# Four changes to a graph network's attention layers: projections transposed, loads and clears reordered, one row more per half on ScalarE, one-hots in pairs of tiles

### Which function is being tuned?

```python
x = x + _L0_gnn_ref(h, W, b, src, dst)          # degree-scaled sum over edges, then @ W + b
x = x + _L1_gnn_ref(h, edge_attr_16, ...)       # a 32x32 matrix per edge, times the source's features, summed
x = x + _L2_gnn_ref(h, edge_index, 3125)        # plain sum over edges
x = x + _L3_gnn_ref(h, ...)                     # three times:
    xl = (x @ Wl).reshape(-1, H, C); xr = (x @ Wr).reshape(-1, H, C)
    e = leaky_relu(xl[src] + xr[dst], 0.2)
    logits = einsum('ehc,hc->eh', e, att)
    alpha = softmax of logits over the edges of one dst
    out = segment_sum(alpha[:, :, None] * xl[src], dst).mean(axis=1) + bias
    x = batch_norm(leaky_relu(out, 0.01) + x)   # the third layer has no leaky_relu
```

### What does the change do?

In `update_block` and at a layer's end the roles of the two operands are exchanged: the weights are stationary, and 400 columns of the sums move, eight pieces of nodes into four strips of 32 partitions times two banks; VectorE then turns the result in 32x32 blocks. At a layer's start only the four loads of `w_lr` stand before the first sources and windows; `att_z` is loaded before the second half's windows, `w_out` and `bgb` behind them, with semaphores of their own. In the second pass ScalarE makes two of each eight rows (GpSimd six), with a signal for each, and VectorE opens the one-hots two tiles at a time. The semaphores are cleared on five engines in turn. A transposed projection has NCOLS = 16 * NT5 = 400 columns.

```diff
                         dve.wait_ge(products, 1)
-                        for k, (lo, hi) in enumerate(((0, 16), (16, NT5))):
-                            got = prod[0:NP5, k, 0:D * (hi - lo)].rearrange("p (t d) -> p t d", d=D)
-                            upd = x_sb[:, lo:hi, :]
-                            if stage == 0:
-                                part = tmp[:, lo:hi, :]
-                                link(dve, dve.tensor_tensor(part, got, inorm[:, lo:hi].unsqueeze(2).to_broadcast(
-                                    [NP5, hi - lo, D]), ALU.mult))
-                                link(dve, dve.tensor_tensor(part, part, b0[:, :].unsqueeze(1).to_broadcast(
-                                    [NP5, hi - lo, D]), ALU.add))
-                                link(dve, dve.tensor_tensor(upd, upd, part, ALU.add))
-                            else:
-                                link(dve, dve.tensor_tensor(upd, upd, got, ALU.add))
+                        link(dve, dve.transpose(turned[:, :, :].rearrange("p t (b q) -> p t b q", b=2),
+                                                prod[:, :, 0:NCOLS].rearrange("p b (q t) -> p t b q", t=NT5)))
+                        got = turned[0:NP5, :, :]
+                        if stage == 0:
+                            link(dve, dve.tensor_tensor(got, got, inorm[:, :].unsqueeze(2).to_broadcast([NP5, NT5, D]),
+                                                        ALU.mult))
+                            link(dve, dve.tensor_tensor(got, got, b0[:, :].unsqueeze(1).to_broadcast([NP5, NT5, D]),
+                                                        ALU.add))
...
-                            cols = slice(t, t + NT5 * (NP5 - 1) + 1, NT5)
-                            if stage == 0:
-                                pe.matmul(got, sums[:, 0, cols], w0[:, :], start=True, stop=False)
-                                last = pe.matmul(got, sums[:, 1, cols], w0[:, :], start=False, stop=True)
-                            else:
-                                pe.matmul(got, sums[:, 0, cols], ident[0:D, 0:D], start=True, stop=False)
-                                last = pe.matmul(got, sums[:, 1, cols], ident[0:D, 0:D], start=False, stop=True)
+                        by = w0[:, :] if stage == 0 else ident[0:D, 0:D]
+                        for b in range(2):
+                            for v in range(2):
+                                for u in range(STRIPS):
+                                    last = pe.matmul(prod[D * u:D * u + D, b, 0:NCOLS], by,
+                                                     sums[:, v, NCOLS * (2 * u + b):NCOLS * (2 * u + b) + NCOLS],
+                                                     start=(v == 0), stop=(v == 1))
                         last.then_inc(products, 1)
 
...
-                    for h in range(HEADS):
-                        sp.dma_start(w_out[D * (h % 4):D * (h % 4) + D, h // 4, :], wl[:, D * h:D * h + D]
-                                     ).then_inc(s["weights"], 16)
-                    sp.dma_start(bgb[:, :, :], a["bgb"][one, :, :].to_broadcast([NP5, 3, D])
-                                 ).then_inc(s["weights"], 16)
-                    sp.wait_ge(s["att_zeroed"], 1)
-                    for h in range(HEADS):
-                        col = 32 - HEADS + h
-                        sp.dma_start(att_z[D * (h % 4):D * (h % 4) + D, h // 4, col:col + 1],
-                                     a["att"][one, h, :].rearrange("o c -> c o")).then_inc(s["weights"], 16)
...
-                    for h in range(2):
-                        far_sources(0, h)
-                        windows(0, h)
+                    far_sources(0, 0)
+                    windows(0, 0)
+                    far_sources(0, 1)
+                    sp.wait_ge(s["att_zeroed"], 1)
+                    for h in range(HEADS):
+                        col = 32 - HEADS + h
+                        sp.dma_start(att_z[D * (h % 4):D * (h % 4) + D, h // 4, col:col + 1],
+                                     a["att"][one, h, :].rearrange("o c -> c o")).then_inc(s["att_loaded"], 16)
+                    windows(0, 1)
+                    for h in range(HEADS):
+                        sp.dma_start(w_out[D * (h % 4):D * (h % 4) + D, h // 4, :], wl[:, D * h:D * h + D]
+                                     ).then_inc(s["out_loaded"], 16)
+                    sp.dma_start(bgb[:, :, :], a["bgb"][one, :, :].to_broadcast([NP5, 3, D])
+                                 ).then_inc(s["out_loaded"], 16)
...
-                    pe.wait_ge(s["weights"], 16 * (4 + 2 * HEADS + 1))
+                    pe.wait_ge(s["weights"], 16 * 4)
...
                     half(0, 0, None, (0, 1))
+                    pe.wait_ge(s["att_loaded"], 16 * HEADS)
                     half(0, 1, (0, 0), (1, 0))
...
+                    POOLED = HALF - 2
...
                                 for u in range(0, HALF, STRIPS):
-                                    for v in range(u, min(u + STRIPS, HALF - 1)):
+                                    for v in range(u, min(u + STRIPS, POOLED)):
...
-                        def last_row(j, h):
+                        def last_rows(j, h):
                             act.wait_ge(s["al_ready"], 2 * j + (h + 1))
                             act.wait_ge(loaded2[h], 16 * j + 16)
                             act.wait_ge(s["part_ready"], 16 * j + (8 * h + 8))
-                            u = HALF - 1
-                            at = 2 * HEADS * (u % STRIPS) + HEADS * (u // STRIPS)
-                            for k in range(HEADS):
-                                done = act.activation(W[:, h, u, D * k:D * k + D], xs[:, h, D * u:D * u + D], ACT.Copy,
-                                                      scale=alpha[:, h, at + k:at + k + 1])
-                            done.then_inc(s["w_act"], 1)
+                            for u in range(POOLED, HALF):
+                                at = 2 * HEADS * (u % STRIPS) + HEADS * (u // STRIPS)
+                                for k in range(HEADS):
+                                    done = act.activation(W[:, h, u, D * k:D * k + D], xs[:, h, D * u:D * u + D], ACT.Copy,
+                                                          scale=alpha[:, h, at + k:at + k + 1])
+                                done.then_inc(s["w_act"], 1)
...
                             for h in range(2):
-                                pe.wait_ge(s["hot_ready"], 2 * j + (h + 1))
                                 for u in range(HALF):
                                     tile = j * CHUNKS + (h * HALF + u)
-                                    if u < HALF - 1:
-                                        pe.wait_ge(s["w_ready"], 14 * j + (7 * h + u + 15))
+                                    if u % 2 == 0:
+                                        pe.wait_ge(s["hot_ready"], HALF * j + (STRIPS * h + u // 2 + 1))
+                                    if u < POOLED:
+                                        pe.wait_ge(s["w_ready"], 2 * POOLED * j + (POOLED * h + u + 1 + 2 * POOLED))
                                     else:
-                                        pe.wait_ge(s["w_act"], 2 * j + (h + 3))
+                                        pe.wait_ge(s["w_act"], 4 * j + (2 * h + u - POOLED + 5))
                                     pe.wait_ge(s["part_added"], tile + 5)
...
-                        def open_half(j, h):
-
-                            dve.wait_ge(s["part_ready"], 16 * j + (8 * h + 8))
+                        def open_two(j, h, u):
+                            dve.wait_ge(s["part_ready"], 16 * j + (8 * h + u + 2))
                             dve.tensor_tensor(
-                                hot[:, h, :, :], iota[:, :].unsqueeze(1).to_broadcast([P, HALF, P]),
-                                loc_full[:, bass.ds(j * CHUNKS + h * HALF, HALF)].unsqueeze(2
-                                    ).to_broadcast([P, HALF, P]),
+                                hot[:, h, u:u + 2, :], iota[:, :].unsqueeze(1).to_broadcast([P, 2, P]),
+                                loc_full[:, bass.ds(j * CHUNKS + (h * HALF + u), 2)].unsqueeze(2
+                                    ).to_broadcast([P, 2, P]),
                                 ALU.is_equal).then_inc(s["hot_ready"], 1)
 
                         def round_(j, more):
...
-                                    if ua == 0:
-                                        open_half(ja, ha)
+                                    if ua % 2 == 0:
+                                        open_two(ja, ha, ua)
...
-                        for t in range(NT5):
-                            got = prod[0:NP5, t // 16, D * (t % 16):D * (t % 16) + D]
-                            cols = slice(t, t + NT5 * (NP5 - 1) + 1, NT5)
-                            for v in range(2):
-                                for k in range(2):
-                                    last = pe.matmul(got, sums3[:, v, k, cols], w_out[:, k, :], start=(v == 0 and k == 0),
```

(65 more changed lines are left out.)

### What did one profiled run look like?

The page is one execution under the profiler, slowest core; times in us unless marked ns, Lnnn a source line. Parts: engine busy times, 40 slices in busy tenths (PEclk is TensorE's granted clock), DMA queues, the critical chain, the costliest instruction groups (busy, mean ns, idle before and its releaser), DMA issues. The chain is left out here.

```text
span 10022.0 us, 247727 instructions
## 1 busy us (share of the span) xinstructions
PE 8198.8 (82%) x70331; PEld 6041.6 (60%) x70331; DVE 7331.0 (73%) x17605; ACT 2881.4 (29%) x9379; POOL 6670.6 (67%) x7166
## 2 busy tenths in 40 slices
PE   6888886999899976699958885887886787888587
PEld 5888884776333324577735554775554675555477
DVE  7999995776899977677745557865556884555786
ACT  0222220110566640011113333423333342333342
POOL 1777775776666650177737775977776895777596
PEclk9555557999565557799979998989998997999898
DMA  1111112111333330012124441004443002444100
GB/s 10 12 12 11 12 11 56 29 29 23 80 77 77 77 103 0 7 29 29 29 63 105 108 105 40 26 20 101 105 108 82 22 26 55 106 105 108 37 26 21
DMA packets 1014626, 521.46 MB, mean 52 GB/s; under 512 B 729255, under 2 KB 959937, under 8 KB 1013536
## 3 DMA queue, kind: packets, MB, share of 16 engines
q1 hardware_dynamic: 846850, 442.02, 16.6%
q0 software_dynamic: 160544, 78.50, 6.0%
q10 hardware_dynamic: 7166, 0.08, 0.2%
HBM read 452.17 MB, written 66.85 MB: 52 GB/s over the span
## 5 line engine op out<-in xcount | busy, mean ns | idle before, releaser
L1537 POOL DMA_INDIRECT xs<-node_table,idx x2142 | 2095.9, 979 | 999.9 <-issue 663.5
L1166 POOL DMA_INDIRECT xs<-node_table,idx x1224 | 1213.5, 991 | 1024.6 <-ACT idx L1176 618.9
L1894 POOL TENSOR_TENSOR peak<-alpha,xs_again 128x256 f32<-128x256 f32 x2142 | 1520.5, 745 | 222.3 <-ACT alpha L1915 214.4
L1959 PE MATMUL acc<-peak 128*128 128x128 f32 x9792 | 1333.7, 287 | 200.4 <-DVE sums L1981 181.7
L1959 PEld LDWEIGHTS acc<-peak 128*128 128x128 f32 x9792 | 1197.7, 192 | 332.2 <-DVE sums L1981 287.0
L543 POOL DMA_INDIRECT records_by_destination<-recd_in,row_in x800 | 975.4, 1219 | 349.2 <-issue 229.1
L1614 DVE SCALAR_TENSOR_TENSOR far_masked<-far_srcb,block_of,far_found 128x128 f32<-128x128 f16 (+1 forms) x2142 | 604.4, 341 | 772.2 <-PE far_found L1689 722.5
L983 POOL DMA_INDIRECT messages_by_source<-m_msgs,m_rows x816 | 795.5, 975 | 429.2 <-issue 242.3
L1981 DVE TENSOR_TENSOR sums<-sums,acc 128x256 f32 x2448 | 890.2, 413 | 250.8 <-PE acc L1959 246.6
L1298 DVE SCALAR_TENSOR_TENSOR masked<-srcb,block_of,found 128x256 f32<-128x256 f16 (+1 forms) x1428 | 575.3, 473 | 342.5 <-PE found L1214 342.5
L905 ACT ACTIVATE m_prod<-m_yb,m_recs 128x32 f32<-128x32 f32 x3264 | 694.8, 317 | 423.6 <-DVE m_msgs L949 370.6
(11 more groups left out here) (278 smaller groups left out, 14942.6 us busy)
## 6 DMA issues: line engine op xcount, KB each, us to landing
locb<-loc_rows SPq DMA_DIRECT2D x306, 512.0 KB
xs<-node_table,idx POOLq DMA_INDIRECT x3366
m_locb<-loc_rows SPq DMA_DIRECT2D x102, 512.0 KB
xwin<-node_table SPq DMA_DIRECT2D x2448, 16.0 KB
xs_again<-gathered SPq DMA_DIRECT2D x306, 128.0 KB, 2.0
gathered<-xs SPq DMA_DIRECT2D x306, 112.0 KB
srcb<-src_rows SPq DMA_DIRECT2D x408, 64.0 KB, 2.8
far_srcb<-src_rows SPq DMA_DIRECT2D x612, 32.0 KB
```

What stands on the lines that cost most here:

```text
L1166: pool.indirect_dma_start(out=xs[:, h, D * u:D * u + D], out_offset=None, in_=htab, in_offset=bass.IndirectOffsetOnAxis(ap=idx[:, h, u:u + ...
L1537: pool.indirect_dma_start(out=xs[:, h, D * u:D * u + D], out_offset=None, in_=htab, in_offset=bass.IndirectOffsetOnAxis(ap=idx[:, h, u:u + ...
L1894: pool.tensor_tensor(W[:, h, v, :].rearrange("p (k f) -> p k f", f=D), alpha[:, h, at:at + HEADS].unsqueeze(2).to_broadcast([P, HEADS, D]) ...
L1959: last = pe.matmul(acc[:, u % 4, P * k:P * k + P], W[:, h, u, P * k:P * k + P], hot[:, h, u, :], start=True, stop=True)
```

### How long did it take before?

| what | value |
|---|---|
| time, median of 3 (lowest to highest) | 10014.47 us (10013.83 to 10015.27) |
| profiled execution: its time, its span | 10023.81 us, 10022.0 us |
| busy: TensorE, weight loads, VectorE | 8198.8, 6041.6, 7331.0 us |
| busy: ScalarE, GpSimd | 2881.4, 6670.6 us |
| mean granted TensorE clock over the execution | 0.831 |
| second pass: GpSimd's products (L1894), 2142 of them, shortest / median / longest | 606 / 612 / 1602 ns |
| second pass: GpSimd's products beside the two one-hots of the round from 6360 us, longest | 1514 and 1593 ns |
| second pass: alpha copy (L1915) of one round and of the next start at | 6351.34 and 6361.34 us |
| second pass: eight products of ScalarE (L1926) | 1.79 us |
| layer start: issues of w_out, bgb and att_z on the DMA queue | 4.69, 0.27, 3.81 us |

### Did it help?

Run time went down by 1.4%.

The changed kernel took 9876.14 us (median of 4 runs, 9874.24 to 9879.40), the kernel before 10014.15 us beside it: a ratio of 0.9861 with a 95% interval of 0.9846 to 0.9876, so 138 us or 1.4% faster. The profiled execution went from 10022.0 to 9872.0 us.

| stage | before, us | after, us | sum of differences |
|---|---|---|---|
| start to the first layer (three updates in it) | 5142.7 | 5087.9 | -54.8 |
| layer start to the first add, layers 1, 2, 3 | 1041.3, 1048.0, 1045.0 | 1042.1, 1041.9, 1045.4 | -4.9 |
| second pass, layers 1, 2, 3 | 509.3, 509.3, 509.6 | 520.1, 523.1, 519.4 | +34.4 |
| projection to the next layer or the end | 70.3, 69.9, 76.6 | 28.5, 28.4, 35.2 | -124.7 |

A forecast was written before the change was run, and what follows sets the result against it. The prediction took GpSimd to bound the attention layer's second pass; second pass 107, projections 159, loads 20 and clears 6 us sum to 292 us saved, giving 9720 us, range 9640 to 9810 us.

The forecast's parts named there:

- 107 us of it were expected to go: Second pass: a round falls from 10.0 to 9.3 us, 0.7 times 153 rounds, about 107 us saved.
- one-hots in eight small pieces let the adds through: Second pass, VectorE: small one-hots remove most of TensorE's waits, GpSimd's stalls stay about the same; round taken as 9.3 us.
- The rival named as the strongest: Second pass: each small one-hot stalls GpSimd 0.9 us, eight per round; round near 14.5 us, time about 10520 us; slower 0.02.
- The rival of strips that don't overlap: Transposed projections: without overlapping strips they give almost nothing, time about 9880 us; no chance of its own given.
- GpSimd twelve products: Second pass: GpSimd keeps twelve of fourteen products a round, so 10.0 less 1.2 is 8.8 us.
- 9.3 us a round that was predicted: Second pass: round length taken for the changed kernel, in place of 10.0 us.
- The prediction's floor: Second pass: TensorE, busy 402.6 us in 46 rounds, needs 9.0 us a round with its turn.
- ScalarE, put at 8.3 us a round: Second pass: ScalarE, doubled to 32 small products of 0.22 us plus copies, needs about 8.3 us a round.
- The projections: Layer ends and updates: transposed, 36 and 17 us saved, three times each, about 159 us.
- the term of the layer's projection: Layer's end: 47 us becomes 10 us at half clock, plus about 1 us for the turn; 36 us saved.
- The loads: Layer's start: moving back later-needed loads, 8.8 us ahead of the first one-hot's, gives about 7 us a layer, 20 us.
- The clears: Semaphore clears on five engines give perhaps 2 us a layer, 6 us in all.

### Why was the prediction right and wrong?

The direction was right, the size was not: 9720 us was predicted (9640 to 9810 us), 9876 us was measured, 138 us less than before. The main cause of that gain is the transposed projections, which alone took 175 us off (10021 to 9846 us). Part of it was lost again in the second pass: 107 us of it were expected to go, and in the trace it became 34 us longer, because its one-hots were cut into pairs of tiles. With whole one-hots again, and all else as changed, the kernel took 9810 us instead of 9876 us, and each layer's second pass 18 us less.

- The step that failed: "one-hots in eight small pieces let the adds through, which should remove most of TensorE's waits, while their stalls of GpSimd stay about the same in total". The waits were not removed. TensorE's matmuls waited for adds 0.6 us a round instead of 1.2 us, but the weight loads before them 1.8 us instead of 1.9 us, and its busy time for the same work rose from 8.7 to 9.5 us a round. What was left out was VectorE itself, the third party, which had no term in the sum: not its 8.4 us of busy time in a round of 10 us (428 us busy in 508 us), and not that it can be the one that waits. A one-hot of two tiles took 0.74 us beside a GpSimd product and 0.41 us without; with GpSimd's products left out all of them took 0.41 to 0.43 us and the round 8.99 us. Eight per round take 5.1 us instead of the 2.9 us of two whole ones, and with about 6.0 us of adds (250.2 us in 41.4 rounds; the two overlap a little) VectorE was full, with 0.35 us idle a round of 10.2 us.
- Behind that measurement stands a rule: the Trainium skill, "SBUF — State Buffer", "SBUF: two separate sides" and "Who interferes with whom", says that VectorE and GpSimd have a shared pair of ports, taken by whichever starts first and kept for the whole instruction, and that a VectorE instruction with two inputs in SBUF meets a GpSimd one that reads SBUF. The trace agrees, with the numbers above, and also in what doesn't wait: the adds, which take one input from PSUM, have medians of 407 to 412 ns in all four combinations of one-hots in pairs or whole and one or two rows.
- The rival named as the strongest, that each small one-hot would stall GpSimd by 0.9 us, did not come about. GpSimd's products became shorter on average, 0.708 us against 0.746 us, and the longest fell from 1602 to 904 ns. More of the price of the meetings was paid by the other engine. The rival of strips that don't overlap was given about 9880 us, which is all but the measured time; that is coincidence, as the strips did overlap.
- "GpSimd twelve products": giving a row to ScalarE, together with the small one-hots, was priced at 0.7 us a round. With whole one-hots it brought 29 us, 0.19 us a round, since TensorE then stood 1.4 us a round behind adds that waited for a one-hot of 1.39 us. The 9.3 us a round that was predicted could be had, but with a size that was not in the change: with four tiles to a one-hot the same kernel took 9686 us, 9.03 us a round. The prediction's floor, 9.0 us of TensorE, was nearly met, though it adds the turn of the attention weights to a busy time that already covers it: all of TensorE's work before was 442.4 us in 508 us, 8.7 us a round. ScalarE, put at 8.3 us a round, was busy for 7.5 us of it.
- The projections were forecast at 159 us and brought 175 us. The mechanism was right, strips of 32 columns do overlap; mis-sized was the term of the layer's projection, 10 us at an estimated half clock. It took 5.6 us at a granted clock of 1.00, straight after the second pass with 1.00, where the 47 us of small matmuls before had been granted 0.54. The updates' projections took 5.6, 4.5 and 3.0 us at 0.50, 0.64 and 0.94, 5.5 us forecast. The Trainium skill, "TensorEngine Tiling (Array Packing)", "Theoretical Speedup", gives up to four times for a dimension of 32 or less; the trace agrees in that four strips start together each 0.34 us while one pass lasts 0.50 us.
- The loads were given 20 us. In the two traces the first passes, where they act, became 4.9 us shorter in all (+0.8, -6.1, +0.4 us by layer). Summed over three layers these passes took 3134 and 3136 us in two kernels with the loads as before, and 3120 to 3130 us in six with them moved, so they brought 4 to 17 us; in a single layer kernels with the same loads differ by up to 9 us. In the second layer the first one-hot did come earlier, 14.4 us after the layer's start instead of 22.2 us, and the first turned tile 8.4 us earlier; but at the third half the lead was 0.6 us. The loads of `w_out` and `bgb`, moved back, now stand on the same queue just ahead of the store of the first gathered features: it is issued 26.7 us after the layer's start, before it was 24.9 us, and GpSimd's third group of gathers waits for an index that ScalarE writes only behind that store. That group started 3.5 us earlier than before, the next two 2.8 and 1.5 us. So a wait at the head of the pass was made shorter, and the gathers, which GpSimd issues almost back to back, gained less. That the moved loads are the reason is read from the two traces and was not tried by a run of its own.
- The clears were given 2 us a layer. From VectorE's last instruction of the first layer (start) to its first of the next it was 6.6 us before and 5.1 us after, 1.5 us less.

### What carries over to other kernels?

Before an instruction is cut into smaller ones on VectorE, price the piece in company, not alone: if it reads two operands from SBUF beside a busy GpSimd, each piece may pay one more wait (here 0.33 us on 0.41 us), and whether that matters is decided by the idle time VectorE has left in a round. Add up all engines of a loop, also the one that no wait names: the middle size won here because eight pieces filled VectorE and two long ones held up the adds that TensorE waits for. A load moved off the head of a queue lands in front of something else; ask what that is, and whether the engine that carries the stage waits for it.

### What did the runs show of the hardware?

- The duration of a VectorE instruction with both inputs in SBUF depended on GpSimd: 256 elements a partition 415 ns at the median without GpSimd's products and 743 ns beside them; its neighbour with one input in PSUM did not change. The wait goes either way: a GpSimd product of 612 ns took up to 1602 ns beside whole one-hots, and up to 904 ns beside pairs.
- The same projection was granted a clock of 0.54 as 47 us of small weight-bound matmuls and of 1.00 as a burst of 5.6 us behind a dense pass.
- Turning 128x800 numbers of 32 bits in 32x32 blocks, from PSUM to SBUF with strides on both sides, took VectorE 1.02 us, like any other pass over 800 elements (0.99 us).
